# Local attention: the reciprocal of a tile's sums moved behind the next tile's maxima on VectorE

## The edit

VectorE's list of a turn is put in another order: after the maxima of tile n come the copies of tile n-2, the row addition of tile n-4 and the reciprocal of tile n-1, instead of the row addition, the copies and the reciprocal of tile n. The instructions, the buffers, the waits of each instruction and the other engines' lists stay as they are.

```diff
             for n in range(NT + 4):
                 if n < NT:
                     maxima(n)
+                if 0 <= n - 2 < NT:
+                    lay_p(n - 2)
                 if 0 <= n - 4 < NT:
                     add_row(n - 4)
-                if 0 <= n - 2 < NT:
-                    lay_p(n - 2)
-                if n < NT:
-                    divide(n)
+                if 0 <= n - 1 < NT:
+                    divide(n - 1)
```

## What the kernel has to compute

```python
WINDOW, HEADS, DIM_HEAD, QK_SCALE = 64, 8, 64, 8.0

def local_attention(q, k, v):                      # b, 8 heads, n, 64
    b, h, n, d = q.shape
    w = n // WINDOW
    bq = q.reshape(b, h, w, WINDOW, d) * QK_SCALE
    bk, bv = look_around(k), look_around(v)         # each window and the one before it
    sim = jnp.einsum('bhwid,bhwjd->bhwij', bq, bk)
    mask = (i < j) | (i > j + WINDOW) | (j == -1)
    sim = jnp.where(mask, -jnp.finfo(sim.dtype).max, sim)
    attn = jax.nn.softmax(sim, axis=-1)
    out = jnp.einsum('bhwij,bhwjd->bhwid', attn, bv)
    return out.reshape(b, h, n, d)

x = x + local_attention(q, k, v).transpose(0, 2, 1, 3).reshape(b, n, INNER) @ wo
```

## The kernel as it stood

| what | value |
| --- | --- |
| time, median of 3 runs (lowest to highest) | 2961.33 us (2958.56 to 2961.39) |
| the profiled execution's own time | 2965.03 us |
| its span | 2962.6 us |
| TensorE matmul, busy | 2431.1 us (82%) |
| VectorE, busy | 1899.7 us (64%) |
| ScalarE, busy | 1562.7 us (53%) |
| GpSimd, busy | 623.9 us (21%) |
| first and last exponential of this attention, start | 2177.0 and 2532.1 us |
| ScalarE idle before its exponentials until the negated maxima of L3421, both layers | 73.4 us, 32 times |

### One profiled run, no edit

The page is one execution under the profiler, slowest core; times in us unless marked ns, Lnnn a source line. Parts: engine busy times, 40 slices in busy tenths (PEclk is TensorE's granted clock), DMA queues, the critical chain, the costliest instruction groups (busy, mean ns, idle before and its releaser), DMA issues. The chain is left out here.

```text
span 2962.6 us, 44543 instructions
## 1 busy us (share of the span) xinstructions
PE 2431.1 (82%) x15642; PEld 1133.6 (38%) x15642; DVE 1899.7 (64%) x2699; ACT 1562.7 (53%) x3161; POOL 623.9 (21%) x1192
## 2 busy tenths in 40 slices
PE   6986566899999999689986999997767877766668
PEld 3543343122222222266752333333346436534523
DVE  4544666999999997221137777773855475458587
ACT  2552452488888888533342777765455356342221
POOL 1770000000000000000010222221753175104246
PEclk7986776799999999889985999999879989977679
DMA  2220003211111110000003222210100000010000
GB/s 78 75 51 0 8 0 102 61 41 48 48 32 40 48 48 2 4 0 1 1 3 97 66 57 67 71 48 12 45 21 2 18 17 2 1 27 2 1 0 15
DMA packets 61976, 93.39 MB, mean 32 GB/s; under 512 B 25108, under 2 KB 37431, under 8 KB 61756
## 3 DMA queue, kind: packets, MB, share of 16 engines
q1 hardware_dynamic: 54108, 86.06, 10.8%
q10 hardware_dynamic: 7648, 4.50, 0.7%
HBM read 75.81 MB, written 10.49 MB: 29 GB/s over the span
## 5 line engine op out<-in xcount | busy, mean ns | idle before, releaser
L861 DVE TENSOR_REDUCE l1a_core_mpart<-l1a_core_psA 128x1 f32<-128x1024 f32 x512 | 601.4, 1219 | 66.1 <-PE l1a_core_psA L778 66.1
L845 ACT ACTIVATE l1a_core_prob<-l1a_core_psB 128x512 f32<-128x512 f32 x1024 | 551.4, 596 | 128.6 <-PE l1a_core_psB L791 126.8
L1203 ACT ACTIVATE l2a_core_prob<-l2a_core_psB 128x384 f32<-128x384 f32 (+3 forms) x656 | 303.7, 525 | 151.5 <-PE l2a_core_psB L1141 145.9
L1226 DVE TENSOR_REDUCE l2a_core_mpart<-l2a_core_psA 128x1 f32<-128x1024 f32 (+4 forms) x352 | 292.0, 879 | 55.8 <-PE l2a_core_psA L1125 54.3
L802 PE MATMUL l1a_core_psV<-l1a_core_prob,l1a_core_vh 128*32 128x512 f32 x2048 | 273.6, 606 | 0.1
L791 PE MATMUL l1a_core_psB<-l1a_core_qh,l1a_core_kh 75*128 75x512 bf16 x640 | 193.7, 384 | 0.8 <-ACT l1a_core_prob L845 0.8
L1157 PE MATMUL l2a_core_psV<-l2a_core_prob,l2a_core_vh 128*32 128x256 f32 (+3 forms) x1856 | 172.2, 426 | 0.5
L1982 DVE SCALAR_TENSOR_TENSOR X<-l1e_psO,W,X 128x128 f32<-128x128 f32 x128 | 36.0, 344 | 200.7 <-PE l1e_psO L1939 200.7
L1971 ACT ACTIVATE l1e_h<-l1e_psH,l1e_w_b 128x512 f32<-128x512 f32 x128 | 87.5, 687 | 136.6 <-PE l1e_psH L1932 136.6
L1070 POOL TENSOR_SCALAR_AFFINE_SELECT l2a_core_prob<-l2a_core_prob 128x128 f32<-128x128 f32 x256 | 74.5, 294 | 331.2 <-ACT l2a_core_prob L1203 327.4
L1939 PEld LDWEIGHTS l1e_psO<-l1e_w_w,l1e_h 128*128 128x128 f32 x1024 | 118.7, 192 | 13.4 <-issue 13.4
(11 more groups left out here) (703 smaller groups left out, 4508.1 us busy)
## 6 DMA issues: line engine op xcount, KB each, us to landing
l2f_tab<-in_rotary SPq DMA_DIRECT2D x32, 128.0 KB, 2.1
l0a_core_qh<-qparts SPq DMA_DIRECT2D x36, 96.0 KB
l0a_core_kh<-kparts SPq DMA_DIRECT2D x36, 96.0 KB
l1a_core_qa<-qparts SPq DMA_DIRECT2D x32, 96.0 KB
l1a_core_ka<-kparts SPq DMA_DIRECT2D x32, 96.0 KB
l2a_core_qa<-qparts SPq DMA_DIRECT2D x32, 96.0 KB
l2a_core_ka<-kparts SPq DMA_DIRECT2D x32, 96.0 KB
l1a_core_qh<-qparts SPq DMA_DIRECT2D x30, 96.0 KB
```

The source lines that it names most:

```text
L845: nc.scalar.activation(prob[u % (2 * PER_KB)][:], psB[u % 3][:], ACT.Exp, scale=scale).then_inc(b_exped, 1)
L861: nc.vector.tensor_reduce(mpart[:, n // 2, n % 2:n % 2 + 1], psA[i % 2][:], AX.X, ALU.max).then_inc(a_freed, 1)
L1203: nc.scalar.activation(prob[n % RING][:, 0:cols], psB[n % 3][:, 0:cols], ACT.Exp, scale=scale).then_inc(b_exped, 1)
L1226: ins = nc.vector.tensor_reduce(mpart[:, place, part:part + 1], psA[i % 2][:, lo * P:hi * P], AX.X, ALU.max)
```

## On the chip

Run time went down by 1.1%.

The changed kernel takes 2924.98 us (median of 4 runs, 2918.76 to 2931.85) against 2959.94 us before (4 runs, 2955.76 to 2961.39); the ratio is 0.9885, with a 95% interval of 0.9864 to 0.9907. The profiled execution after has a span of 2917.0 us.

The account below looks back on a forecast made before the run. A loop over two tiles, 10.25 to 10.99 us, was taken to bound the attention: 0.5 to 0.85 us less per tile, on 32 tiles 15 to 27 us. Forecast 2938 us, 8 times in 10 between 2927 and 2949.

Parts of the forecast that it names:

- The start of each layer gains a little more.: First tiles of each attention layer: a little more gain than the 0.5 to 0.85 us per tile, no size given.
- a loop over two tiles: Local attention after the change: transposes, scores, maxima, ScalarE's copy, value matmuls; 10.25 to 10.99 us, 5.1 to 5.5 per tile.
- The steady tiles: Local attention in steady state: 5.1 to 5.5 us per tile in place of 5.97, 0.5 to 0.85 us less.
- unheld: VectorE's negated maxima not held by GpSimd's product: 0.20 us, two-tile loop 10.25 us.
- held: VectorE's negated maxima ending together with GpSimd's product, as if held by it: 0.94 us, two-tile loop 10.99 us.
- The way to end slower: Late reciprocal puts GpSimd's product into a 4.75 us loop; 1.3 us more from GpSimd's copies: 6.05 per tile, 2967; slower 0.04.
- The end: End of each attention layer: loses some, the last reciprocal standing behind copies and a row addition; no size given.

## Review

### Why the prediction was right in its mechanism and wrong in its size

The kernel was forecast to fall from 2961 to 2938 us, with 2927 to 2949 as the range. It fell to 2924.98 us, ratio 0.9885 (0.9864 to 0.9907): the direction was right, the time lies 2 us below the range.

**The main cause.** Before, VectorE's list, which it works off in order, held the reciprocal of a tile, and with it the wait for the tile's last exponential, ahead of the next tile's maxima. So ScalarE had no bias for its next exponentials until it had finished the last ones and VectorE had made the reciprocal and the maxima. With the reciprocal one turn later this wait is gone from every tile but a layer's first. The two attention runs became 34.1 us shorter: 16.4 us in the first four intervals between tiles (50.3 us before, 33.9 us after, both layers), 16.0 us in the eleven that follow (134.8 to 118.8 us; some 3 us of the 134.8 us stand in intervals with a mean granted clock of 0.72 to 0.83, where the changed kernel had 1.00; without these the 16.0 us would be about 13) and 1.8 us at the end. With the new order in the first five turns only, the kernel took 2947.52 us, 13 us less than before, and its profile showed the 16 us of the start alone.

**The step that failed: "The start of each layer gains a little more."** The sum priced all 32 tiles alike, at 0.5 to 0.85 us, which makes 4 to 7 us of the eight first intervals (four in each layer), and put "a little" on top. They gained 16.4 us, 2.0 us each. The price came from a loop over two tiles (transposes, next scores, maxima, exponentials, ScalarE's copy of the attention output, value matmuls, transposes), and this loop needs ScalarE's copy and the value matmuls. In the first turns these have no tile to work on, so the loop does not exist yet, and the exponentials of a tile follow those before with little or no wait: in layer two the exponentials of the first five tiles began within 15.6 us (2415.23 to 2430.85), where it had been 23.8 us. The old loop, from exponentials to reciprocal to maxima to exponentials, did bind from the first tile on (about 6 us per tile). About ten microseconds are missing in this one term, most of the 12 us by which the gain (35 us) is above the forecast one (23 us). That the reciprocal's place makes this part, and not the swap or the clock, was shown: moved alone it brought the first four intervals of a layer to 17.07 us, and the swap alone left them at 25.14 us.

**The steady tiles: right.** A loop of 10.25 to 10.99 us over two tiles was forecast; it measured 10.61 us, 5.30 us per tile in place of 5.97. Single tiles alternate (4.52 and 6.09, or 5.10 and 5.51 us), the pairs agree. That it is this loop was shown by lengthening one member: a second ScalarE copy, which takes 0.47 us of it, made two tiles 11.10 us. The forecast put the negated maxima at 0.20 us unheld or 0.94 us held by GpSimd's product. They took 0.45 us in most tiles, since now GpSimd's copy holds them; with that copy cut from 512 to 16 columns they took 0.17 us and two tiles 10.33 us.

**The way to end slower: not there, but without the swap its loop sets the pace.** Feared was that the late reciprocal sends GpSimd's product into a loop of its own. This loop through reciprocal, product, transposes, copies and row addition was priced at 4.75 us. It shows at 4.52 us in the shorter intervals of the changed kernel, below 5.30. With the row addition left ahead of the copies it took 5.72 us and set the pace, still under 5.97, and the kernel took 2933.61 us against 2960.79. So the reciprocal's place gives the start and a part of the steady gain, and the swap lets the steady tile come down from 5.72 to 5.30 us. The swap with the reciprocal in its old place left steady tiles at 5.97 us and gave 2953.24 us against 2960.79, ratio 0.9984 (0.9968 to 1.0), hardly clear of the noise; what its profile shows shorter is the end of each layer.

**The end: the loss is there, and the swap pays it.** It was forecast to lose some to the late reciprocal. It took 17.45 and 17.31 us after, 17.47 and 19.05 us before, but at different granted clocks (0.90 and 0.90 against 1.00 and 0.91). At 1.00 one layer's end took 17.47 us in the old order, 18.91 us with the reciprocal alone moved and 14.42 us with the swap alone: about 1.4 us lost to the late reciprocal and 3 us won by the swap, one profile each. The changed kernel's end at 1.00 was not seen.

**Not the whole cause in the steady tiles: a hold.** Of the old 5.97 us, 0.77 us was time in which GpSimd's product held the negated maxima. With the old order and the product made to wait until after them, a steady tile took 5.19 us and the kernel 2935.19 us against 2956.00. So the steady part of the gain could be had without moving the reciprocal; the first four intervals, 22.09 us in that kernel and 17 us in the changed one, could not. In the changed kernel part of the steady gain is a shorter hold: with 0.94 in place of 0.45 us the loop would be 11.10 us, 5.55 us per tile, an estimate from its members. By it some 0.25 of the 0.67 us per tile are the hold's and 0.42 the reciprocal's. Not tried: the changed order with the negated maxima free of any hold and nothing left out.

### What to carry to other kernels

In an in-order list, a small operation that waits for another engine delays all that stands behind it: put what the other engine needs next ahead of it, and then look at what the late operation now delays (here the copies had to come ahead of the row addition). Price the first and last turns of a software pipeline by the engines that have work in them, not by the steady loop. When a small operation ends each time with another engine's operation, read its time as a wait. Before stretches of two profiles are compared, see whether the granted clock was the same in both.

### What the runs showed of the hardware

VectorE's negated maxima (128x8, both inputs in SBUF) take 0.17 us alone, 0.94 us when they meet GpSimd's 1.90 us product and 0.45 us when they meet its 0.61 us copy, and they end 0.02 us after it (2222.59 + 0.61 = 2223.20 and 2222.77 + 0.45 = 2223.22). No idle time is shown before them: the hold is inside the operation's duration. The reduction, which reads PSUM, was not stretched while the product ran: before, it took 1.17 us at 2236.26 with the product running from 2236.49, and 1.17 us as well where the product was made to wait until after the negated maxima.

The Trainium skill, page "SBUF — State Buffer", section "SBUF: two separate sides", says that VectorE and GpSimd share a pair of SBUF ports as an exclusive lock for a whole instruction, taken by a VectorE operation with two SBUF inputs against a GpSimd operation that reads SBUF. The 0.17, 0.45 and 0.94 us here agree with it. I knew of the hold by the product from the rows; that a copy with one input holds as well, and that the hold was 0.77 of 5.97 us, I had not expected.
